# Two score banks for attention 2 in the drain, other PSUM banks for the experts, and earlier first units

### What does this kernel compute?

```python
x = x + _L0_attn_ref(_L0_cond_ref(x, itok_B_0_2, ...), Wq, Wk, Wv, Wo, bo)      # attention 1
x = x + _L0_ffn_ref(_L0_cond2_ref(x, itok_B_0_8, ...), ...)                    # adapter, attention 2, experts

def _L0_ffn_ref(x, ...):
    x = x + attention(layernorm(x, ln1_w), c_attn_w, c_proj_w)
    x = x + moe_mlp(layernorm(x, ln2_w), router_w, w1, w2)

def moe_mlp(x, router_w, w1, w2):
    probs = softmax(xf @ router_w); rw, sel = top_k(probs, 2); rw = rw / rw.sum(-1)
    h = gelu(einsum('nc,ecf->enf', xf, w1e)); y_all = einsum('enf,efc->nec', h, w2e)
    ...   # the two picked experts, weighted by rw
```

### What was edited?

Score group m of attention 2 (m counts groups of four heads) goes, from m = 16 on, to bank m % 2 of the two score banks, and waits for the exponentials of the group before the previous one. The up parts of odd units from 5 on use attention 1's output bank, those of even units its transpose bank. The down parts of units 0 to 7 share one bank, later ones alternate between that and the adapter's bank. Units 0 to 3 have their up parts at the end of step 7; the other units are spread anew, so that step 13 keeps one down part where it had four. The router's selection of the two experts is split from its weights and stands at the end of the odd steps, the weights in slot 0 of the next step.

```diff
-        chunks_at, units_at = {}, {}
-        for i in range(4):
-            for st in range(B, B + 4):
-                chunks_at[st, "abcd"[i]] = (4 * (st - B) + i,)
-                units_at[st + 1, i] = (4 * (st - B) + i,)
-            chunks_at[B + 4, i] = (16 + i,)
-            chunks_at[B + 4, "abcd"[i]] = (20 + i,)
-            units_at[B + 4, "abcd"[i]] = (16 + i,)
-            units_at[B + 5, i] = (20 + i,)
+        chunks_at = {(B - 1, "c"): (0,), (B - 1, "d"): (1, 2, 3), (B, "b"): (4,), (B, "c"): (5,), (B, "d"): (6, 7),
+                     (B + 1, "c"): (8,), (B + 1, "d"): (9, 10, 11),
+                     (B + 2, "a"): (12,), (B + 2, "b"): (13,), (B + 2, "c"): (14,), (B + 2, "d"): (15,),
+                     (B + 3, "c"): (16,), (B + 3, "d"): (17, 18, 19),
+                     (B + 4, 0): (20,), (B + 4, 1): (21,), (B + 4, 2): (22,), (B + 4, 3): (23,)}
+        units_at = {(B, 1): (0,), (B, 2): (1,), (B, 3): (2,), (B, "a"): (3,),
+                    (B + 1, 0): (4,), (B + 1, 1): (5,), (B + 1, 2): (6,), (B + 1, 3): (7,),
+                    (B + 2, 0): (8,), (B + 2, 1): (9,), (B + 2, 2): (10,), (B + 2, 3): (11,),
+                    (B + 3, 0): (12,), (B + 3, 1): (13,), (B + 3, 2): (14,), (B + 3, 3): (15,),
+                    (B + 4, 0): (16,), (B + 4, 1): (17,), (B + 4, 2): (18,), (B + 4, 3): (19,),
+                    (B + 4, "a"): (20,), (B + 4, "b"): (21,), (B + 4, "d"): (22,), (B + 5, 0): (23,)}
...
-        b_moe = [b_proj, b_out1]
+        both_from = GB * NG
+
+        def score2_bank(m):
+            return b_score[1 if m < both_from else m % 2]
+
+        def moe_bank(k):
+            return b_proj if k < NE else (b_proj, b_adapt)[k % 2]
...
         def hidden_moe(n):
-            return (b_score[0], b_probT[0])[n % 2]
+            return (b_probT[0], b_score[0] if n < 4 else b_out1)[n % 2]
...
@@ transpose_probs
+                if t == 0 and m == (B - 1) * NG:
+                    pe.wait_ge(gelu_done, 3)
...
             def score2(b, g):
-                free_scores(1, b * NG + g)
+                m = b * NG + g
+                if m < both_from:
+                    free_scores(1, m)
+                elif m == both_from:
+                    pe.wait_ge(gelu_done, 4)
+                else:
+                    pe.wait_ge(exp_done[1], m - 1)
+                into = score2_bank(m)
...
@@ moe_in
                 if n == 0:
                     pe.wait_ge(ld_moe, 32)
+                    pe.wait_ge(pT_done[0], (B - 1) * NG)
+                elif n == 1:
                     pe.wait_ge(exp_done[0], B * NG)
+                elif n == 4:
                     pe.wait_ge(pT_done[0], B * NG)
+                elif n == 5:
+                    pe.wait_ge(x2_done, B)
...
@@ moe_out
                 if k == 0:
-                    pe.wait_ge(x2_done, B)
+                    pe.wait_ge(qv_evac, 4 * B)
+                elif k <= NE:
+                    pe.wait_ge(moe_acc, k)
+                elif k == NE + 1:
+                    pe.wait_ge(qk_done, B)
+                    pe.wait_ge(v_done, B)
+                else:
+                    pe.wait_ge(moe_acc, k - 1)
                 pe.wait_ge(gelu_done, k + 1)
-                if k >= 2:
-                    pe.wait_ge(moe_acc, k - 1)
...
@@ VectorE's program
-                    if g == 1 and step in weights_at:
-                        router_weights(weights_at[step])
...
+                    if g == 0 and step in weights_at:
+                        router_weights(weights_at[step])
                     moe_adds(step, g)
...
+                if r is not None and r % GM == GM - 1:
+                    router_picks(r // GM)
                 moe_adds(step, "d")
```

More of the change, by code:

```diff
@@ L638, in score2 @@
             def score2(b, g):
-                free_scores(1, b * NG + g)
+                m = b * NG + g
[6 more added lines that the diff above has]
+                into = score2_bank(m)
                 pe.wait_ge(ld_pack[b % 2], 96 * (b // 2 + 1))
-                mm(b_score[1][:, :], ident_bf[:, :], causal[:, :, :], start=True, stop=False)
+                mm(into[:, :], ident_bf[:, :], causal[:, :, :], start=True, stop=False)
                 for j in range(HG):
                     head = NG * j + g
-                    last = mm(b_score[1][:, j * P:(j + 1) * P], q2p[b % 2][:, head, :], k2p[b % 2][:, head, :],
+                    last = mm(into[:, j * P:(j + 1) * P], q2p[b % 2][:, head, :], k2p[b % 2][:, head, :],
                               start=False, stop=(j == HG - 1))
@@ L700, in moe_out @@
                 if k == 0:
-                    pe.wait_ge(x2_done, B)
+                    pe.wait_ge(qv_evac, 4 * B)
[6 more added lines that the diff above has]
+                    pe.wait_ge(moe_acc, k - 1)
                 pe.wait_ge(gelu_done, k + 1)
-                if k >= 2:
-                    pe.wait_ge(moe_acc, k - 1)
                 for bb in range(GM):
                     for c in range(MC):
-                        last = mm(b_moe[k % 2][:, bb * P:(bb + 1) * P],
+                        last = mm(moe_bank(k)[:, bb * P:(bb + 1) * P],
                                   hM[k % 4][:, (c * GM + bb) * P:(c * GM + bb + 1) * P], mw2[:, e * MC + c, :],
@@ L780, in _ @@
                 moe(step, "d")
+            moe_in(last_group)
             for k in range(last_group, n_units):
[L782 to L785, removed]
+                if k + 1 < n_units:
+                    moe_in(k + 1)
+                moe_out(k)
         @block.scalar
@@ L847, in exponentials @@
                     head = g * HG + h
-                    last = a_(prob[t][b % 2][:, head, :], b_score[t][:, h * P:(h + 1) * P], ACT.Exp,
+                    shown = (score2_bank(m) if t else b_score[0])[:, h * P:(h + 1) * P]
+                    last = a_(prob[t][b % 2][:, head, :], shown, ACT.Exp,
                               bias=negmax[t][b % 2][:, head:head + 1], accum_out=rowsum[t][b % 2][:, head:head + 1])
@@ L1035, in rowmax @@
             def rowmax(t, b, g):
-                dve.wait_ge(scores[t], NG * b + g + 1)
+                m = NG * b + g
+                dve.wait_ge(scores[t], m + 1)
+                shown = score2_bank(m) if t else b_score[0]
                 v.tensor_reduce(negmax[t][b % 2][:, g * HG:(g + 1) * HG],
-                                b_score[t][:, :].rearrange("p (h k) -> p h k", h=HG), AX.X, ALU.max,
+                                shown[:, :].rearrange("p (h k) -> p h k", h=HG), AX.X, ALU.max,
                                 negate=True).then_inc(negmax_done[t], 1)
@@ L1077, in router_shift, with router_picks @@
                 v.tensor_tensor(r_a[:, part, :], lg[:, part, :], bc(r_m[:, part], NE), ALU.subtract).then_inc(r_shift, 1)
-            def router_weights(grp):
+            def router_picks(grp):
                 part = slice(grp * GM, (grp + 1) * GM)
                 lg_, b_, rk = lg[:, part, :], r_b[:, part, :], rank[:, part, :]
-                o1, o2, w_, m_ = oh1[:, part, :], oh2[:, part, :], wtok[:, part, :], r_m[:, part]
+                o1, o2, m_ = oh1[:, part, :], oh2[:, part, :], r_m[:, part]
                 def pick(dst):
@@ L1095, in router_weights @@
                 link(v.tensor_tensor(o1, o1, o2, ALU.add))
+            def router_weights(grp):
+                part = slice(grp * GM, (grp + 1) * GM)
+                w_, m_ = wtok[:, part, :], r_m[:, part]
                 dve.wait_ge(r_exp, grp + 1)
-                link(v.tensor_tensor(w_, r_c[:, part, :], o1, ALU.mult))
+                link(v.tensor_tensor(w_, r_c[:, part, :], oh1[:, part, :], ALU.mult))
                 link(v.tensor_reduce(m_, w_, AX.X, ALU.add))
@@ L1111, in moe_add @@
                     b = g * GM + bb
-                    last = v.scalar_tensor_tensor(acc[:, b, :], (b_proj, b_out1)[k % 2][:, bb * P:(bb + 1) * P],
+                    last = v.scalar_tensor_tensor(acc[:, b, :], moe_bank(k)[:, bb * P:(bb + 1) * P],
                                                   wtok[:, b, e:e + 1], acc[:, b, :], op0=ALU.mult, op1=ALU.add)
```

### What did one profiled run look like?

The page is one execution under the profiler, slowest core; times in us unless marked ns, Lnnn a source line. Parts: engine busy times, 40 slices in busy tenths (PEclk is TensorE's granted clock), DMA queues, the critical chain, the costliest instruction groups (busy, mean ns, idle before and its releaser), DMA issues.

```text
span 374.3 us, 7249 instructions
## 1 busy us (share of the span) xinstructions
PE 334.8 (89%) x2372; PEld 255.5 (68%) x2372; DVE 204.0 (54%) x604; ACT 195.6 (52%) x695; POOL 116.2 (31%) x171
## 2 busy tenths in 40 slices
PE   3999899999999889897998989987989877999986
PEld 2457867566887667685886867664677755788876
DVE  4602243625153956759377595868337673643653
ACT  1221123254654537287576875956565768683341
POOL 8000200012221244255536556464343522320100
PEclk9999999999999999999999999999598999899999
DMA  4995550510024014132131321304013130000000
GB/s 125 315 324 154 181 171 4 149 55 0 2 71 155 0 27 107 26 89 43 42 67 25 93 36 34 81 24 105 2 42 66 42 66 14 2 3 14 4 14 16
DMA packets 47657, 26.12 MB, mean 70 GB/s; under 512 B 22788, under 2 KB 44164, under 8 KB 47492
## 3 DMA queue, kind: packets, MB, share of 16 engines
q1 hardware_dynamic: 47188, 25.58, 25.0%
q10 hardware_dynamic: 432, 0.08, 0.1%
HBM read 21.97 MB, written 3.67 MB: 69 GB/s over the span
## 4 chain that ended last, share of the span: by engine, by line
PE 67%; DVE 16%; ACT 9%; issue 6%; DMA 1%; POOL 0%; ACTq 0%; DVEq 0%
PE bank L694 7%; PE bank L573 6%; PE bank L707 6%; PE bank L477 6%; PE bank L557 6%; PE bank L495 6%; PE bank L583 5%; PE bank L607 5%; PE bank L507 4%; PE bank L481 4%; DVE negmax L1037 3%; PE bank L560 3%; ACT prob L848 3%; DVE k L1053 2%; PE bank L598 2%
## 5 line engine op out<-in xcount | busy, mean ns | idle before, releaser
L1037 DVE TENSOR_REDUCE negmax<-bank 128x4 f32<-128x512 f32 x64 | 44.1, 690 | 46.5 <-PE bank L573 24.2
L402 POOL TENSOR_TENSOR prob<-prob,rinv 128x512 f32<-128x512 f32 x32 | 33.3, 1040 | 93.3 <-DVE rinv L1043 93.2
L848 ACT ACTIVATE prob<-bank,negmax 128x128 f32<-128x128 f32 x128 | 45.0, 364 | 25.5 <-DVE negmax L1037 25.5
L857 ACT ACTIVATE probT<-bank 128x512 f32<-128x512 f32 x64 | 37.7, 594 | 6.1 <-PE bank L583 5.9
L707 PE MATMUL bank<-hid_all,xTw 128*128 128x128 f32 x256 | 35.8, 287 | 1.0 <-ACT xTw L876 1.0
L573 PE MATMUL bank<-k,q 128*128 128x256 f32 x128 | 34.0, 388 | 2.9 <-ACT prob L848 2.8
L707 PEld LDWEIGHTS bank<-hid_all,xTw 128*128 128x128 f32 x256 | 33.0, 196 | 4.5 <-issue 2.2
L694 PE MATMUL bank<-sT,hid_all 128*128 128x256 f32 x128 | 33.6, 387 | 0.3 <-ACT xTw L876 0.3
L876 ACT ACTIVATE xTw<-bank 128x512 f32<-128x512 f32 x32 | 18.8, 597 | 27.3 <-PE bank L694 17.6
L973 DVE TENSOR_SCALAR hid_all<-bank 128x512 f32<-128x512 f32 x20 | 13.8, 691 | 33.9 <-PE bank L477 17.5
L1112 DVE SCALAR_TENSOR_TENSOR sT<-bank,wtok,sT 128x128 f32<-128x128 f32 x64 | 19.5, 345 | 23.5 <-PE bank L707 23.5
(11 more groups left out here) (149 smaller groups left out, 681.4 us busy)
## 6 DMA issues: line engine op xcount, KB each, us to landing
ew<-in_L_cond_expert_wi SPq DMA_DIRECT2D x8, 512.0 KB, 3.8
ew<-in_L_cond_expert_wo SPq DMA_DIRECT2D x8, 512.0 KB, 5.3
k_dram<-pieces SPq DMA_DIRECT2D x24, 96.0 KB, 1.7
ew<-q_dram SPq DMA_DIRECT2D x24, 96.0 KB
ew<-k_dram SPq DMA_DIRECT2D x24, 96.0 KB
hid_all<-in_L_ffn_w SPq DMA_DIRECT2D x1, 1024.0 KB, 4.9
sw<-in_L_cond_share_wi SPq DMA_DIRECT2D x3, 256.0 KB, 4.6
sw<-in_L_cond_share_wo SPq DMA_DIRECT2D x3, 256.0 KB, 5.5
```

The costliest lines, as they stand in the source:

```text
L402: g.tensor_tensor(part, part, rinv[t][b % 2][:, heads].unsqueeze(2).broadcast_to([P, HG, P]), ALU.mult).then_inc(norm_done[t], 1)
L848: last = a_(prob[t][b % 2][:, head, :], b_score[t][:, h * P:(h + 1) * P], ACT.Exp, bias=negmax[t][b % 2][:, head:head + 1], accum_out=rows ...
L857: a_(probT[t][m % 2][:, :, :], b_probT[t][:, :], ACT.Copy).then_inc(pT_done[t], 1)
L1037: v.tensor_reduce(negmax[t][b % 2][:, g * HG:(g + 1) * HG], b_score[t][:, :].rearrange("p (h k) -> p h k", h=HG), AX.X, ALU.max, negate=Tr ...
```

### How long did it take before?

| what | before |
| --- | --- |
| time, median of 3 | 376.84 us |
| the profiled execution: time, span | 376.26 us, 374.3 us |
| TensorE busy | 334.8 us (89%) |
| VectorE, ScalarE, GpSimd busy | 204.0, 195.6, 116.2 us |
| mean granted TensorE clock | 0.977 |
| steps 8 to 13 and the end (251.4 to 374.3 us): TensorE busy | 107.12 of 122.90 us |
| chain that ended last: TensorE, VectorE, ScalarE | 67%, 16%, 9% |

### What happened to the run time?

Change in run time: -1.6%.

The changed kernel takes 370.49 us (median of 20 runs, 368.13 to 374.38) against 376.98 us for the kernel before in the same sitting: -6.49 us, a ratio of 0.984 with a 95% interval of 0.9814 to 0.9865. The time lies inside the predicted range.

A forecast was written before the change was run, and what follows sets the result against it. Past 251 us TensorE was taken as busiest but not always fed; its idle time could shrink. Terms -5 - 1.5 - 4 + 1.7 + 0.5 = -8.3 us gave 368.5 us, range 363.5 to 374 us.

The forecast's parts named there:

- 5 us for the banks: Attention 2's score groups past 251 us: alternating two score banks returns 5 of 7.1 us of waits for exponentials.
- ScalarE's order and the table load: Drain: ScalarE runs evacuation, exponentials, evacuation in order, plus a 1.28 us table load, so not all 7.1 us return.
- 1.5 us for the router chain: First drain step: splitting the router's small operations on VectorE gains 1.5 us, from a 1.6 us output evacuation wait.
- some 4 us: Drain: fewer waits bring fewer low-clock stretches behind them, returning some 4 us; called the least certain term.
- roughly 1.7 us of idle time: Last layer norm: two units instead of five fill TensorE, so roughly 1.7 us of idle time appears, a loss.
- the prediction's slower case: Drain and end: in-order ScalarE queue becomes the gate, thinner end idles with low clock; about 379 us, chance slower 0.08.
- 0.5 us: Behind the early units: an extra ScalarE table load may cost 0.5 us.

### Why was the prediction right, and where its terms were off?

**The main cause: the second score bank.** With one bank, each score group of attention 2 waits until the exponentials of the group before are read. In the kernel before those waits were 7.1 us after 225 us; in the changed kernel none are left. With the score bank made single again and everything else as changed, the kernel took 375.79 us instead of 370.49, waits for exponentials of 7.6 us came back, and at the same mean clock of 0.991 the profiled span was 5.9 us longer. That kernel kept the new banks of the experts, so those aren't the cause. The other way round, the kernel before with the new banks alone, without the early units and the split, took 371.27 us, as much as the full change gives within the intervals (0.983 and 0.984 of the time before).

**"5 us for the banks" of 7.1 us.** The prediction took 5 of the 7.1 us of waits for exponentials as gain. Right in mechanism, and close in size: 5.7 us of waits and 5.9 us of span between one bank and two, all else equal. The prediction's reason for the shortfall, ScalarE's order and the table load, is what the trace shows in one place. In step 9 of the kernel before the second score group waited for the exponentials; in the changed kernel TensorE runs past it and stops right behind that score group, at the adapter's matmul, whose input ScalarE makes behind those same exponentials. First the kernel before, then the changed one:

```profile
280.36 0.34 ACT L918 ACTIVATE hA<-bank,ab 32x128 f32<-32x128 f32 x1
...
280.54 0.39 PE L641 MATMUL bank<-causal,ident_bf 128*128 128x512 bf16 x1 [1.21 <-ACT sw L848]
```

```profile
279.63 1.28 ACT L877 ACT_TABLE_LOAD   x1
280.92 0.37 ACT L877 ACTIVATE sw<-bank,negmax 128x128 f32<-128x128 f32 x1
...
282.31 0.34 ACT L947 ACTIVATE hA<-bank,ab 32x128 f32<-32x128 f32 x1
...
282.71 0.48 PE L636 MATMUL bank<-aw,hA 32*128 32x128 f32 x2 [0.99 <-ACT hA L947]
```

Of 1.21 us that the bank cost in this slot, 0.99 us came back under another name. Over the whole drain most didn't: of 7.6 us of waits for exponentials with one bank, 5.7 us were saved with two (all waits together 17.6 and 11.9 us), so 1.9 us came back elsewhere.

**"1.5 us for the router chain".** Here the mechanism failed: the term put TensorE's 1.6 us wait in the first drain step down to the router's chain, and took the split to remove it. With the split alone in the kernel before, that wait stood unchanged at 1.64 us, and the kernel was about 0.4% slower (378.42 against 377.16 us). The likely reason is that the selection, moved to the end of the step, stood before the copy that the adapter's matmul needs, and TensorE waited 3.15 us for it. In the full change with the chain whole again in slot 0 the wait was absent, so it isn't the split that removes it; nor is it the banks, since with the new banks alone it was 2.0 us. That leaves the new places of the units, which no run had alone. The kernel with the whole chain took 372.58 us against 370.49 for the split one, about 0.4% more. So the split paid only in the full change, where four early up parts cover its place. On top of the new banks the split and the new places of the units together made no difference that can be told: 0.9831 (0.9793 to 0.987) without them, 0.984 (0.9814 to 0.9865) with them.

**"some 4 us" from the granted clock.** The prediction expected fewer waits to bring fewer low-clock stretches. Not settled. In the two profiled executions the low-clock stretches of the drain lost 8.1 us before (9.6 us at 0.51, 3.7 us at 0.54, 5.0 us at 0.66) and 3.4 us after (5.7 us at 0.70, 3.7 us at 0.54), which is 4.7 us less and looks like the forecast. The third stretch of the kernel before is this one (us, five engines, clock, DMA share, GB/s):

```profile
318.80:323.80 5.00, 5.00 (x42) 3.88 (x35) 3.13 (x8) 3.17 (x16) 1.99 (x2) 0.66 0.02 3
```

But the mean clock didn't order the times of the kernel before: its runs beside the experiments at 0.977 took 376.41 to 377.88 us, and one 379.85 us; those at 0.991 took 373.72 to 377.54 us. In the changed kernel a higher clock went with shorter times: medians of 371.43 us at 0.985 and 0.986 (five runs), 369.69 us at 0.991 (eight), 368.32 us at 0.995 (three). And at the same mean clock of 0.991 the changed kernel took some 7 us less than the kernel before. With the banks alone the long stretch behind the wait of step 8 stayed and the gain was there all the same. So the clock isn't needed to explain the gain, and what it adds in the median stays open; no run held the clock fixed.

**"roughly 1.7 us of idle time" at the end.** The prediction saw that two units in place of five would leave TensorE idle during the last layer norm. Right in mechanism, a little too large: the wait ahead of the last transpose is 1.28 us. (The rows that the term rests on give about 1.2 us: the layer norm ends at 352.6 us, and two units would have ended near 351.4.) A part of the prediction's slower case also came true, that the thinner end brings a low-clock stretch of its own: the eight up matmuls behind that wait took 3.60 us instead of 1.97 at a clock of 0.54. But this cost almost nothing. From the last transpose to the end of the span the kernel before takes 374.3 - 354.23 = 20.1 us and the changed one 367.1 - 346.88 = 20.2 us. The kernel before waited in the same place, 0.79 us at the router's matmul and 1.01 us for gelu's output:

```profile
355.29 0.61 PE L677 MATMUL bank<-rw_s,sT 128*128 128x8 f32 x4 [0.79 <-DVE sT L1202]
355.76 1.97 PE L694 MATMUL bank<-sT,hid_all 128*128 128x256 f32 x8
358.74 1.16 PE L707 MATMUL bank<-hid_all,xTw 128*128 128x128 f32 x8 [1.01 <-ACT xTw L876]
```

In the changed kernel these waits are 0.38 us and none, so the slow matmuls filled time that was idle before.

**"0.5 us" for a further table load.** Fair in size: ScalarE runs 14 table loads in place of 12. Behind the new one at 255.75 us TensorE waits 0.77 us for the evacuation of the transposes, a wait that the kernel before doesn't have in that step. No run took that load out alone.

**The sum.** Forecast -8.3 us, measured -6.5 us. The term for the banks held: 5 us forecast, 5.3 us between one score bank and two. What was mis-sized is the rest, forecast at 1.5 + 4 - 1.7 - 0.5 = 3.3 us of gain on top. With the score bank made single and the rest of the change in place the kernel gained 1.4 us (375.79 against 377.16 us), which isn't clear of noise; with the new banks alone it gained 5.9 us, and the rest added nothing to that which can be told. That the forecast of 368.5 us still came within 2 us is partly luck, since the router's term failed in its mechanism and the clock's isn't shown.

### What carries over to other kernels?

When the matmul engine waits for a reader to free its accumulator bank, look for banks whose owner has already finished in that stage: a second bank was worth 1.2% here, and on top of the new banks the earlier units and the split chain gave nothing that could be told. Before moving a chain of small operations on an in-order engine, look for what stands behind it in the new place and whether another engine has work to cover it; the same move cost about 0.4% alone and paid about 0.4% where other work stood in its place. Work pulled forward to fill gaps is missing at the end, so check what it used to hide there.

### What did the runs show of the hardware that was not expected?

The granted clock fell behind short waits, not only long ones: in the kernel before behind waits of 1.64, 1.21 and 1.74 us, in the changed kernel behind one of 1.28 us. But the length of one wait doesn't tell. Waits of 0.97, 0.99 and 1.00 us in the changed kernel and of 1.17 us in the kernel before had no low clock behind them, while the changed kernel's stretch at 0.70 began behind three shorter ones, 0.38, 0.74 and 0.54 us:

```profile
289.77 0.43 PE L674 MATMUL bank<-probT,v 128*32 128x128 f32 x8 [0.38 <-ACT probT L886]
290.93 0.33 PE L640 MATMUL bank<-ident,eT 128*128 128x128 f32 x1 [0.74 <-DVE eT L1210]
291.81 0.30 PE L690 MATMUL bank<-ident,eT 128*128 128x128 f32 x1 [0.54 <-DVE oT L1226]
...
293.11 1.78 PE L717 MATMUL bank<-sT,hid_all 128*128 128x256 f32 x4
```

Nor does the wait set how long the clock stays low: behind the same 1.64 us wait, attention 1's last `output1`, sixteen matmuls, took 3.72 us in the kernel before, at a clock near 0.51, and 2.02 us with the router's split alone. The levels are those of half and full clock, 1.2 and 2.4 GHz: the changed kernel, too, took 2.02 us for these matmuls, at a clock of 1.00.

A switch between gelu and exponentials on ScalarE cost 1.28 us and nothing more in the rows: the instruction before the load ended at 279.61 us, the load ran from 279.63 to 280.91 us, and the first exponential began at 280.92 us. The Trainium skill, "ScalarE: Activation LUTs", section "What ACT_TABLE_LOAD costs", gives about 1283 ns for the load, which agrees, and about 1380 ns of drain on top of it, which no row here shows.
